# Graph attention: transposed one-hots from broadcast indices, flags inside the factors' matmul, and sums in one block

## The chip, the cores and the metric

The kernel runs on one core of one Trainium2 chip. The metric is the device time of one execution, in microseconds. Before the change it was 1943.66 us, the median of 3 runs (1941.41 to 1946.81).

## What is computed

A graph network over 1250 nodes of 512 features and 40000 edges, sorted by destination. It has two layers: an attention layer (GATv2, 8 heads of 64) with a feed-forward part, and an edge-convolution layer with batch normalisation; layer norms stand between them. The change touches the attention alone:

```python
xl = (x @ Wl).reshape(-1, HEADS, C)
xr = (x @ Wr).reshape(-1, HEADS, C)
h = jax.nn.leaky_relu(xl[src] + xr[dst], NEG_SLOPE)
e = jnp.einsum('ehc,hc->eh', h, att)
m = jax.ops.segment_max(e, dst, num_segments=N_NODES)
ex = jnp.exp(e - m[dst])
denom = jax.ops.segment_sum(ex, dst, num_segments=N_NODES)
alpha = ex / (denom[dst] + 1e-16)
msg = alpha[..., None] * xl[src]
out = jax.ops.segment_sum(msg, dst, num_segments=N_NODES)
```

## The kernel before

The edges are padded so that each group of 256 (CE) has destinations in one window of 64 rows (WD); there are 176 groups (NG). Four lanes, each a quarter of the list, are worked side by side: iteration i of 44 (NB) takes group i of every lane, 1024 edges in eight tiles (u = 0 to 7) of 128, two for each lane.

The program has one instruction stream for each engine; the order in each is written out by hand, and semaphores join them. One iteration of the attention loop:

- **POOL** issues eight indirect DMAs (L484), one a tile, that gather xl[src] into a ring of 24 tiles, so three iterations. `go_ahead(i, u)` holds them back: u = 0 to 3 of iteration i wait for the sums of group u of iteration i-3, u = 4 and 5 for units 1 and 3 of iteration i-1, u = 6 and 7 for its transposed weights and its first scores.
- **PE**, `sums_of_rows(i, n)`, eight units: unit n adds xl[src] and xr[dst], transposed (features on partitions), for lane n % 4 and feature half n // 4, in a bank of PSUM. Four transposes bring the gathered rows (L1333); two matmuls (L1341) multiply xr of the window (`xr_now`) by `ot`, the one-hot of the destinations with rows of the window on partitions. Three banks (Z_BANKS) go round.
- **ACT**, `leaky(i, n)` (L581), turns a unit into the activation zr and frees its bank.
- **PE**, `scores(i, 0)` and `scores(i, 1)` (L1352, L1356), multiplies by the attention vector and adds the linear part. Its end, sc_done, is what DVE waits for.
- **DVE**, `running_max(i)`, scans the scores forwards and backwards with a table `pen` that restarts at a new destination (L991, L993), subtracts the maximum (L995), and makes the factors `dlt` and `ind` (L999 to L1003) by which the sum of a destination is rescaled that goes over from the group before. `build_onehot(i + 3)` (L981) makes the one-hot of the destinations with edges on partitions, twice side by side. `weigh_rows(i)` (L1012), four operations, multiplies the gathered rows by their weights in place. `add_windows(i)` rescales the running window (L1025, L1026) and adds the new sums (L1028), which PE must have finished.
- **ACT** exponentiates (`weights`, L586), copies the transposed weights (L591), exponentiates the factors (`rescale`, L598), stores finished windows (`keep_window`, L604) and copies xr of the next window to `xr_now` (`stage_rows`, L575).
- **PE**, one iteration behind: `weights_T(i-1)` (L1364), `rescale(i-1)` (L1373, and L1374 that adds a flag for groups that begin with a new destination), and `sum_by_dst(i-1, j)` (L1386), which multiplies the one-hot by the weighed rows, two matmuls for each tile of lane j.
- **SP** brings the `pen` rows (L331), four small DMAs an iteration.

`ot` comes from `onehot`: PE transposes four tiles at a time (`onehot_T(i+1, hf)`, L1321) into the same three banks, in a round of ten with the eight units, and ACT casts the result out (`transposed_onehot`, L569). PE's order in an iteration is: units 0 to 3, onehot_T(.., 0), weights_T, rescale, scores(.., 0), units 4 and 5, sums of lanes 0 and 1, units 6 and 7, onehot_T(.., 1), sums of lanes 2 and 3, scores(.., 1). ACT's is: leaky 0 and 1, weights, leaky 2, weights_by_edge, rescale, leaky 3, the cast of onehot_T(.., 0), four windows, then leaky 4 to 7 with one stage_rows behind each, and the second cast.

## Time and profile before

| | us |
|---|---|
| median of the 3 runs | 1943.66 |
| profiled execution | 1943.15 |
| its span | 1941.4 |
| PE busy in the span | 1615.3 (83%) |
| DVE busy | 1014.1 (52%) |
| ACT busy | 854.5 (44%) |
| POOL busy | 834.0 (43%) |

The attention loop takes about 121 to 820 us of the span. Behind it come the feed-forward part, the second layer's edge stage and its dense part. In a timeline line the first number is when a group of like instructions starts, the second how long it lasts; the bracket gives how long the engine had been idle and who ended that. "issue" means that the profile shows nothing waited for, "remote" that the signal came from something it can't name. A busy PE may be a PE whose matmuls' ends are modelled. Spans of POOL are the time in which it makes the descriptors of a gather; the data move later.

### The profile page before, as it was taken

What the parts mean: (1) busy time and instruction counts of PE and PEld (TensorE: products, weight loads), DVE (VectorE), ACT (ScalarE), POOL (GpSimd) and SP (SyncE); (2) the same over time, 40 slices, a digit from 0 to 9 for tenths busy, and PEclk for the clock granted to TensorE, in tenths of its full rate; (3) what the DMA queues carried; (4) which work ended last, traced back from release to release, by engine and by line L of the source; (5) the groups of instructions that cost most, each with busy time, mean ns of one, the idle gap of its engine ahead of it and who ended that gap; (6) DMA issues with size and microseconds to landing.
All of it is one profiled execution on the core that took longest, in us unless ns stands there. A gap on an engine that the chain in (4) does not pass through costs nothing.

```text
span 1941.4 us, 31970 instructions
## 1 busy us (share of the span) xinstructions
PE 1615.3 (83%) x10190; PEld 961.4 (50%) x10190; DVE 1014.1 (52%) x1973; ACT 854.5 (44%) x1901; POOL 834.0 (43%) x751
## 2 busy tenths in 40 slices
PE   5857999999999999819999987777777777788995
PEld 2435666666666666614444644344344343444543
DVE  5514777666777667664000146566565665563205
ACT  2225666656666666514011115455454454443313
POOL 3034777776777767220000005555555555550000
PEclk9978999999999999959999998989998999889997
DMA  9553555555555555550000057666666666661001
GB/s 317 144 154 103 144 144 143 146 145 148 144 143 144 149 153 142 169 163 13 0 0 0 0 135 207 198 181 189 181 185 176 171 178 176 172 173 31 1 0 53
DMA packets 130159, 253.26 MB, mean 130 GB/s; under 512 B 63396, under 2 KB 70284, under 8 KB 129290
## 3 DMA queue, kind: packets, MB, share of 16 engines
q0 software_dynamic: 56864, 188.89, 34.8%
q1 hardware_dynamic: 72778, 61.86, 11.0%
q8 instruction: 84, 1.38, 0.3%
q14 instruction: 81, 0.66, 0.1%
q10 hardware_dynamic: 352, 0.48, 0.1%
HBM read 232.48 MB, written 18.74 MB: 129 GB/s over the span
## 4 chain that ended last, share of the span: by engine, by line
PE 64%; another core or an unknown queue 12%; DVE 8%; ACT 6%; issue 5%; DMA 3%; DVEq 1%; SPq 1%; POOL 0%; ACTq 0%; POOLq 0%
PE ps L1386 9%; PE ps L1497 8%; PE ps L1478 7%; PE ps L1465 7%; PE ps L1507 6%; PE ps L1333 4%; PE ps L1341 4%; PE ps L1352 3%; PE ps L1558 3%; PE ps L1544 3%; PE ps L1310 2%; PE ps L1487 2%; ACT rows L689 2%; ACT zr L581 2%
## 5 line engine op out<-in xcount | busy, mean ns | idle before, releaser
L504 POOL DMA_INDIRECT rows<-x_tab,src_idx x352 | 340.3, 967 | 567.3 <-DMA x_tab<-vrow 313.1
L484 POOL DMA_INDIRECT gat<-xl_tab,src_idx x352 | 459.6, 1306 | 285.4 <-issue 92.3
L1158 DVE TENSOR_TENSOR rows<-rows,ps 128x512 f32<-128x512 f32 x352 | 240.8, 685 | 220.0 <-remote 109.7
L1507 PE MATMUL ps<-rows,onehot 128*64 128x256 f32 x1408 | 226.9, 430 | 125.4 <-ACT rows L689 99.7
L581 ACT ACTIVATE zr<-ps 128x512 f32<-128x512 f32 x352 | 204.8, 594 | 198.8 <-PE ps L1341 175.2
L689 ACT ACTIVATE rows<-rows 128x512 f32<-128x512 f32 x352 | 222.3, 632 | 67.0 <-DVE rows L1158 48.2
L1333 PE MATMUL ps<-ident_r,gat_r 128*128 128x128 f32 x1408 | 184.5, 248 | 46.9 <-issue 18.7
L1507 PEld LDWEIGHTS ps<-rows,onehot 128*64 128x64 f32 x1408 | 85.5, 146 | 247.8 <-ACT rows L689 121.5
L1012 DVE TENSOR_TENSOR gat<-gat 128x1024 f32<-128x1024 f32 x176 | 203.5, 1218 | 3.1 <-ACT gat L591 2.5
L1333 PEld LDWEIGHTS ps<-ident_r,gat_r 128*128 128x128 f32 x1408 | 147.6, 142 | 103.5 <-issue 58.7
L1386 PE MATMUL ps<-gat,onehot 128*64 128x260 f32 x1408 | 175.1, 391 | 1.2 <-DVE gat L1012 1.2
L676 ACT CAST eaT<-ps 128x256 fp32r<-128x256 f32 x176 | 65.6, 373 | 240.2 <-remote 129.6
L1341 PE MATMUL ps<-ot,xr_now 128*128 128x256 f32 x704 | 168.7, 321 | 2.1 <-issue 2.0
L1497 PE MATMUL ps<-We_hi,eaT 128*128 128x512 f32 x352 | 162.6, 462 | 0.0
L1497 PE MATMUL ps<-We_lo,eaT 128*128 128x512 f32 x352 | 148.1, 421 | 0.0
L1465 PE MATMUL ps<-hT,W_sb 128*128 128x512 f32 (+1 forms) x384 | 137.8, 518 | 1.7 <-ACT hT L542 1.7
L1478 PE MATMUL ps<-W_sb,hid 128*128 128x512 f32 (+1 forms) x320 | 137.8, 592 | 0.0
L1352 PE MATMUL ps<-zr,att_pad 128*32 128x256 f32 x1408 | 125.0, 396 | 8.8 <-ACT zr L581 8.2
L1386 PEld LDWEIGHTS ps<-gat,onehot 128*64 128x64 f32 x1408 | 94.5, 137 | 50.6 <-issue 2.4
L1028 DVE TENSOR_TENSOR cur<-cur,ps 128x1040 f32<-128x1040 f32 x43 | 53.3, 1238 | 121.1 <-PE ps L1386 121.1
L575 ACT CAST xr_now<-xr_tab 128x512 fp32r x176 | 107.9, 613 | 8.3 <-issue 6.1
L660 ACT ACTIVATE hid<-ps,par 128x512 f32<-128x512 f32 (+1 forms) x48 | 29.0, 611 | 184.7 <-PE ps L1465 184.7
(264 smaller groups left out, 2083.7 us busy)
## 6 DMA issues: line engine op xcount, KB each, us to landing
ea_g<-ea_pad SPq DMA_DIRECT2D x176, 64.0 KB
ea_pad<-in_edge_attr_dram SPq DMA_DIRECT2D x1, 10000.0 KB, 33.5
gat<-xl_tab,src_idx POOLq DMA_INDIRECT x352
rows<-x_tab,src_idx POOLq DMA_INDIRECT x352
W_sb<-in_L_gnn_W_dram SPq DMA_DIRECT2D x4, 1024.0 KB, 9.1
W_sb<-in_L_gnn_W_dram SPq DMA_DIRECT2D x16, 256.0 KB, 5.2
pen<-pen_tab SPq DMA_DIRECT2D x176, 8.0 KB
xl_tab<-xl_sb SPq DMA_DIRECT2D x10, 264.0 KB, 2.3
```

Of the source, the lines that this page charges most:

```text
L484: g.indirect_dma_start(out=gat[:, ring_of(i, u), :], out_offset=None, in_=xl_tab[:, :], in_offset=bass.IndirectOffsetOnAxis(ap=src_idx[:, ...
L504: g.indirect_dma_start(out=rows2[:, t % RING, :], out_offset=None, in_=x2_tab[:, :], in_offset=bass.IndirectOffsetOnAxis(ap=src_idx[:, t:t ...
L581: a.activation(zr[:, j, 2 * cp:2 * cp + 2, :].rearrange("p c e -> p (c e)"), ps[:, at % Z_BANKS, :], ACT.Relu).then_inc(S["unit_done"], 1)
L689: a.activation(rows2[:, t % RING, :], rows2[:, t % RING, :], ACT.Relu).then_inc(S["m2_ready"], 1)
L1158: v.tensor_tensor(rows2[:, t % RING, :], rows2[:, t % RING, :], ps[:, pr_bank[t % 4], :], ALU.add).then_inc(S["t_ready"], 1)
L1333: tm.matmul(ps[:, at % Z_BANKS, c2 * CE + k * P:c2 * CE + (k + 1) * P].bitcast(FR), gat_r[:, ring_of(i, 2 * j + k), cp * HW + c2 * P:cp * ...
L1341: m = tm.matmul(ps[:, at % Z_BANKS, c2 * CE:(c2 + 1) * CE], xr_now[:, j, c * P:(c + 1) * P], ot[:, i % 2, j * CE:(j + 1) * CE], start=Fals ...
L1386: m = tm.matmul(ps[b * WD:(b + 1) * WD, 4 + j, 0:SW], onehot[:, i % 4, u, b * WD:(b + 1) * WD].bitcast(F32), gat[:, ring_of(i, u), b * HW: ...
L1465: m = tm.matmul(ps[:, f1_bank[n % 4], 0:w], W1_sb[:, c, f * P:(f + 1) * P], hT[:, c, ch * D:ch * D + w], start=(c == 0), stop=(c == FC - 1))
L1478: m = tm.matmul(ps[0:r, 4 + t % 2, :], hid[:, f, (t - 4 * ch) * P:(t - 4 * ch) * P + r], W2_sb[:, f, :], start=(f == 0), stop=(f == F1 // ...
L1497: m = tm.matmul(ps[:, pr_bank[t % 4], :], eaT[:, G % 2, k * P:(k + 1) * P], tab[:], start=(part == 0), stop=(part == 1))
L1507: m = tm.matmul(ps[b * WD:(b + 1) * WD, SUM_BANK[G % 3], 0:SB], onehot2[:, G % 4, k, :], rows2[:, t % RING, b * SB:(b + 1) * SB], start=(k ...
```

## The change

- The destinations relative to their window, `rel`, are stored in a DRAM table `rel_tab` (once, before the loop, ahead of the first gather). In each iteration SP broadcasts four of its rows to all partitions (`destinations(i)`, four DMAs of 128 x 1 KB), and DVE compares them with the partition's row number, in place, in one tensor_scalar of 128x1024 (`onehot_T(i + 2)`, behind `weigh_rows(i)`). PE's L1321 and ACT's L569 go. PE's units wait for `ot_ready`.
- `onehot` loses its second copy: L981 writes 128x512 instead of 128x1024.
- The flags of new destinations come in as a third block of `lane_head` and a scalar in the operation of L1000, so the matmul L1374 goes. A few operations are added before the loop.
- PE does units 4 to 7 one behind the other and then the four sums in a block. ACT does leaky 4 to 7 and then the four stage_rows.
- Some semaphores are merged; units are numbered 8i + n.

The core of the diff:

```diff
-UNITS = [("z", 0), ("z", 1), ("z", 2), ("z", 3), ("ot", 0), ("z", 4), ("z", 5), ("z", 6), ("z", 7), ("ot", 1)]
...
-        pen_tab = dram("pen_tab", [NG, CE])
+        pen_tab, rel_tab = dram("pen_tab", [NG, CE]), dram("rel_tab", [NG, CE])
...
-        onehot = view(z_hT, "onehot", [P, 4, BT, 2 * WD], FR)
-        assert 4 * BT * 2 * WD <= FC * NP
-        ot = view(z_ot, "ot", [P, 2, LANES * CE], FR)
+        onehot = view(z_hT, "onehot", [P, 4, BT, WD])
+        assert 4 * BT * WD <= FC * NP
+        ot, rel_all = view(z_ot, "ot", [P, 2, LANES * CE], FR), view(z_ot, "rel_all", [P, 2, LANES * CE])
...
+        def unit(i, n):
+            return 2 * LANES * i + n
...
-            sp.wait_ge(S["pen_tab_in"], 32)
+            sp.wait_ge(S["pen_ready"], 2)
+            for b in range(2):
+                sp.dma_start(rel_tab[b * HG:(b + 1) * HG, :], rel[:, b, :]).then_inc(S["pen_tab_in"], 16)
+            sp.wait_ge(S["pen_tab_in"], 64)
+            sp.wait_ge(S["spread_p"], 3)
             sp.wait_ge(S["cur_zero"], 2)
+
+            def destinations(i):
+                for j in range(LANES):
+                    sp.dma_start(rel_all[:, i % 2, j * CE:(j + 1) * CE],
+                                 rel_tab[NB * j + i, :].partition_broadcast(P)).then_inc(rel_in[i % 2], 16)
+
+            for s in range(2):
+                sp.wait_ge(xr_moved[s], 64 * NT // 2)
+            destinations(0)
+            destinations(1)
             for i in range(NB):
+                if i >= 2:
+                    sp.wait_ge(S["unit_ready"], unit(i - 1, 0))
+                    destinations(i)
...
-            pool.wait_ge(S["pen_tab_in"], 32)
+            pool.wait_ge(S["pen_tab_in"], 64)
...
-            def transposed_onehot(i, hf):
-                n = unit["ot", i, hf]
-                act.wait_ge(S["unit_ready"], n + 1)
-                a.copy(ot[:, i % 2, hf * D:(hf + 1) * D], ps[:, n % Z_BANKS, :]).then_inc(S["unit_done"], 1)
...
-                if more:
-                    transposed_onehot(i + 1, 0)
                 if i > 1:
                     for j in range(LANES):
                         keep_window(i - 2, j)
                 for j in range(LANES):
                     if z:
                         leaky(i, LANES + j)
+                for j in range(LANES):
                     if more:
                         stage_rows(i + 1, j)
-                if more:
-                    transposed_onehot(i + 1, 1)
...
+                v.scalar_tensor_tensor(rel[:], win[:].unsqueeze(2).broadcast_to([HG, 2, CE]), -float(WD), lst_f[:, :, 0, :],
+                                       ALU.mult, ALU.add).then_inc(S["pen_ready"], 1)
...
-                v.tensor_copy(d1_lane[:], ps[:, 6, 0:NB])
-                link(v.tensor_copy(still_lane[:], ps[:, 6, WD:WD + NB]))
+                v.tensor_copy(still_lane[:], ps[:, 6, WD:WD + NB])
+                v.tensor_scalar(fresh_lane[:], ps[:, 6, 2 * WD:2 * WD + NB], fresh_row[:, 0:1], None, ALU.mult)
+                link(v.tensor_scalar(d1_lane[:], ps[:, 6, 0:NB], 5.0, None, ALU.add))
+                link(v.tensor_scalar(cols[:, 14:15], fresh_row[:], -1.0, 1.0, ALU.mult, ALU.add))
+                link(v.tensor_scalar(d1_lane[:], d1_lane[:], cols[:, 14:15], -5.0, ALU.mult, ALU.add))
...
-                                iota2[:].unsqueeze(1).unsqueeze(1).broadcast_to([P, LANES, 2, 2 * WD]),
-                                d.unsqueeze(3).broadcast_to([P, LANES, 2, 2 * WD]), ALU.is_equal).then_inc(S["o_ready"], 1)
+                                iota[:, 0:WD].unsqueeze(1).unsqueeze(1).broadcast_to([P, LANES, 2, WD]),
+                                d.unsqueeze(3).broadcast_to([P, LANES, 2, WD]), ALU.is_equal).then_inc(S["o_ready"], 1)
+
+            def onehot_T(i):
+
+                dve.wait_ge(rel_in[i % 2], 64 * (i // 2 + 1))
+                v.tensor_scalar(ot[:, i % 2, :], rel_all[:, i % 2, :], row_of[:, 0:1], None, ALU.is_equal).then_inc(S["ot_ready"], 1)
...
-                link(v.tensor_tensor(tiny[:, 1:2], before, top[:, 0:1], ALU.subtract))
+                link(v.scalar_tensor_tensor(tiny[:, 1:2], before, fresh_lane[:, i:i + 1], top[:, 0:1], ALU.add, ALU.subtract))
...
+            onehot_T(0)
             build_onehot(0)
+            onehot_T(1)
             build_onehot(1)
             build_onehot(2)
...
                 weigh_rows(i)
+                if i + 2 < NB:
+                    onehot_T(i + 2)
...
-            def onehot_T(i, hf):
-
-                n = unit["ot", i, hf]
-                pe.wait_ge(S["o_ready"], i + 1)
-                need(pe, S["unit_done"], n - Z_BANKS + 1)
-                for q in range(BT // 2):
-                    m = tm.matmul(ps[:, n % Z_BANKS, q * P:(q + 1) * P].bitcast(FR), onehot[:, i % 4, hf * BT // 2 + q, :], ident_r[:],
-                                  start=True, stop=True, is_transpose=True)
-                m.then_inc(S["unit_ready"], 1)
...
-                    pe.wait_ge(S["unit_done"], unit["ot", i, j // 2] + 1)
+                    pe.wait_ge(S["ot_ready"], i + 1)
...
-                tm.matmul(o, ind[:], dlt[:], start=True, stop=False)
-                tm.matmul(o, ones[0:1, :], fresh[:, i::NB].unsqueeze(2).broadcast_to([1, LANES, HB]), start=False,
-                          stop=True).then_inc(S["f_p"], 1)
+                tm.matmul(o, ind[:], dlt[:], start=True, stop=True).then_inc(S["f_p"], 1)
...
-            onehot_T(0, 0)
-            onehot_T(0, 1)
             for i in range(NB + 1):
-                z, more = i < NB, i + 1 < NB
+                z = i < NB
                 if z:
                     for n in range(LANES):
                         sums_of_rows(i, n)
-                if more:
-                    onehot_T(i + 1, 0)
                 if i:
                     weights_T(i - 1)
                     if i > 1:
...
                 if z:
                     scores(i, 0)
                 if z:
-                    sums_of_rows(i, 4)
-                    sums_of_rows(i, 5)
+                    for n in range(LANES, 2 * LANES):
+                        sums_of_rows(i, n)
                 if i:
-                    sum_by_dst(i - 1, 0)
-                    sum_by_dst(i - 1, 1)
-                if z:
-                    sums_of_rows(i, 6)
-                    sums_of_rows(i, 7)
-                if more:
-                    onehot_T(i + 1, 1)
-                if i:
-                    sum_by_dst(i - 1, 2)
-                    sum_by_dst(i - 1, 3)
```

## Rows read from the trace of the kernel before

**Rows 1.** windows: us, busy PE, PEld, DVE, ACT, POOL; clock, DMA share, GB/s:
```profile
300.00:790.00 490.00, 450.01 (x4560) 322.86 (x4558) 341.42 (x485) 308.21 (x707) 342.51 (x257) 1.00 0.54 145
...
599.70:606.50 6.80, 6.08 (x75) 4.53 (x75) 2.24 (x4) 3.46 (x7) 3.81 (x4) 1.00 0.71 194
606.50:608.50 2.00, 1.55 (x16) 1.41 (x14) 1.93 (x7) 1.20 (x5) 1.36 (x2) 1.00 0.05 19
```

**Rows 2.** what DVE waited for before L991 (us, times):
```profile
  remote: 63.3, 36
```

**Rows 3.** timeline of PE: start us, us, instructions [idle before <-releaser]:
```profile
603.19 0.62 PE L1356 MATMUL ps<-ident,gat 128*8 128x128 f32 x16
...
605.35 0.38 PE L1333 MATMUL ps<-ident_r,gat_r 128*128 128x128 f32 x3 [0.72 <-issue]
...
608.01 0.36 PE L1364 MATMUL ps<-ident_r,wex_r 128*128 128x128 f32 x2 [0.45 <-ACT wex L586]
...
608.54 0.39 PE L1374 MATMUL ps<-fresh,ones 1*128 1x16 f32 x2
...
612.05 1.97 PE L1386 MATMUL ps<-gat,onehot 128*64 128x260 f32 x16
...
615.23 0.45 PE L1321 MATMUL ps<-ident_r,onehot 128*128 128x128 f32 x4
```

**Rows 4.** timeline of DVE, the same stretch:
```profile
605.58 0.74 DVE L991 TENSOR_TENSOR_SCAN fwd<-pen,fwd,ps 128x256 f32<-128x256 f32 x1 [1.77 <-remote]
...
608.07 1.22 DVE L981 TENSOR_TENSOR onehot<-iota,drel 128x1024 fp32r<-128x1024 f32 x1
609.21 4.62 DVE L1012 TENSOR_TENSOR gat<-gat 128x1024 f32<-128x1024 f32 x4
...
613.84 1.22 DVE L1026 TENSOR_TENSOR cur<-cur,fac 128x1024 f32<-128x1024 f32 x1
...
620.83 0.75 DVE L991 TENSOR_TENSOR_SCAN fwd<-pen,fwd,ps 128x256 f32<-128x256 f32 x1 [1.76 <-remote]
```

**Rows 5.** timeline of POOL, the same stretch:
```profile
603.55 0.95 POOL L484 DMA_INDIRECT gat<-xl_tab,src_idx  x1 [0.30 <-issue]
606.83 0.98 POOL L484 DMA_INDIRECT gat<-xl_tab,src_idx  x1 [2.34 <-PE ps L1341]
608.11 2.00 POOL L484 DMA_INDIRECT gat<-xl_tab,src_idx  x1 [0.30 <-issue]
...
614.97 0.95 POOL L484 DMA_INDIRECT gat<-xl_tab,src_idx  x1 [0.30 <-issue]
```

**Rows 6.** timeline of DVE, around the exception:
```profile
498.96 0.75 DVE L991 TENSOR_TENSOR_SCAN fwd<-pen,fwd,ps 128x256 f32<-128x256 f32 x1 [1.76 <-remote]
...
512.77 0.75 DVE L991 TENSOR_TENSOR_SCAN fwd<-pen,fwd,ps 128x256 f32<-128x256 f32 x1 [0.36 <-PE ps L1356]
...
529.47 0.75 DVE L991 TENSOR_TENSOR_SCAN fwd<-pen,fwd,ps 128x256 f32<-128x256 f32 x1 [2.50 <-remote]
```

**Rows 7.** timeline of POOL, first and last gather before the loop; before the exception:
```profile
121.20 0.97 POOL L484 DMA_INDIRECT gat<-xl_tab,src_idx  x1 [70.78 <-DMA pen_tab<-peq]
...
150.17 0.95 POOL L484 DMA_INDIRECT gat<-xl_tab,src_idx  x1 [0.30 <-issue]
...
510.89 0.95 POOL L484 DMA_INDIRECT gat<-xl_tab,src_idx  x1 [0.33 <-issue]
```

**Rows 8.** timeline of ACT, at the end of the first gathers:
```profile
155.11 0.60 ACT L581 ACTIVATE zr<-ps 128x512 f32<-128x512 f32 x1 [16.32 <-remote]
```

**Rows 9.** groups by line: busy us, mean ns of one | idle before:
```profile
L968 DVE TENSOR_TENSOR xr_lo<-ps,xr_hi 128x512 fp32r<-128x512 f32 x10 | 6.9, 690 | 14.8 <-ACT xr_hi L563 14.8
...
L1119 DVE TENSOR_SCALAR rows<-x_sb,cols 128x4096 f32<-128x4096 f32 x1 | 2.4, 2350 | 0.0
...
L1119 DVE TENSOR_SCALAR rows<-x_sb,cols 128x512 f32<-128x512 f32 x2 | 1.0, 481 | 0.0
```

**Rows 10.** timeline of SP's queue, the two table stores:
```profile
117.67 0.93 SPq L324 DMA_DIRECT2D pen_tab<-peq  x2
```

More of the change, by code:

```diff
@@ L175, in gnn_kernel @@
         att_bc = put(rp, "att_bc", [P, D])
+        rel = view(rp[0], "rel", [HG, 2, CE])
         lst_i = put(rp, "lst_i", [HG, 2, 2, CE], I32)
@@ L255, in gnn_kernel @@
         pen_in = [sem(f"pen_in{i}") for i in range(2)]
+        rel_in = [sem(f"rel_in{i}") for i in range(2)]
         ea_in = [sem(f"ea_in{i}") for i in range(4)]
@@ L267, in gnn_kernel @@
         block = ctx.enter_context(nc.Block())
-        unit = {("ot", 0, 0): 0, ("ot", 0, 1): 1}
-        for i in range(NB):
-            for what in UNITS:
-                if what[0] == "z" or i + 1 < NB:
-                    unit[what[0], i + (what[0] == "ot"), what[1]] = len(unit)
+        def unit(i, n):
+            return 2 * LANES * i + n
         def tile_of(i, u):
@@ L334, in _ @@
             sp.wait_ge(S["xr_staged"], NG)
-            sp.wait_ge(S["unit_ready"], len(unit))
+            sp.wait_ge(S["unit_ready"], unit(NB, 0))
             for c in range(FC):
@@ L778, in window_columns @@
             def window_columns():
-                dve.wait_ge(S["gcol_in"], 10)
+                dve.wait_ge(S["gcol_in"], 11)
                 link(v.tensor_copy(gcol[:], gcol_i[:]))
+                link(v.tensor_scalar(gcol_i[:], gcol_i[:], WD - 1, None, ALU.bitwise_and))
+                v.tensor_copy(row_of[:], gcol_i[:, 0:1])
                 dve.wait_ge(S["spread_p"], 1)
@@ L903, in lane_masks @@
             def lane_masks():
-                dve.wait_ge(S["gcol_in"], 10)
-                v.tensor_tensor(lane_head[:, 0, :], lane_head[:, 0, :], lane_head[:, 1, :], ALU.add)
+                dve.wait_ge(S["gcol_in"], 11)
+                v.tensor_reduce(fresh_row[:], lane_head[:, 2, 0::HB], AX, ALU.add)
+                link(v.tensor_tensor(lane_head[:, 0, :], lane_head[:, 0, :], lane_head[:, 1, :], ALU.add))
+                v.tensor_tensor(lane_head[:, 0, :], lane_head[:, 0, :], lane_head[:, 2, :], ALU.add)
                 link(v.tensor_reduce(half_sum[:], half_of[:], AX, ALU.add))
@@ L1276, in lane_tables @@
             def lane_tables():
-                pe.wait_ge(S["seam_rows"], 1)
-                for k, row in enumerate((dfirst, still)):
+                pe.wait_ge(S["rows_ready"], 3)
+                for k, row in enumerate((dfirst, still, fresh)):
                     for j in range(LANES):
```

51 lines of the change are left out of this document (26 added, 25 removed).

## The prediction

> **What bounds the kernel now.** I read the page first. The profiled execution took 1943.15 us with a span of 1941.4, so 1.75 us lie around it; the median of the runs, 1943.66, stands 0.5 us above that execution. All that I add up below is a difference, made on 1943.15 and then moved by this 0.5. The change touches the attention loop alone (44 iterations between 121 and 820 us) and what prepares it. In the windows view of 300 to 790 us no engine is full: PE is busy 450.01 of 490 us, POOL 342.51, DVE 341.42, ACT 308.21, the DMA engines 0.54 [rows 1]. So PE is nearest to the bound, and 40 us are missing from it, 1.24 us for each of some 32 iterations.
>
> The place where they are missing shows in the timelines. The scan of the maxima, L991, starts an iteration on DVE; it began at 605.58 and 620.83 [rows 4], a period of 15.25 us. PE's last score matmuls (L1356), which it waits for, were recorded until 603.81, and DVE sat idle for 1.77 us more, released by "remote"; PE itself stopped in the middle of a unit of the next iteration and went on at 605.35 after 0.72 us with no cause that the profile sees [rows 3, 4]. The view of that line counts 36 such waits in 44 iterations, 63.3 us together [rows 2]. ACT has the same thing once, and far larger: 16.32 us, "remote", ending at 155.11 [rows 8], after POOL had issued the first 24 gathers back to back, from 121.20 to 150.17 + 0.95 [rows 7]. So a signal of PE seems to arrive late while POOL issues gathers quickly. In the loop POOL issues eight per iteration: 606.83 (0.98), 608.11 (2.00), then two of about that length, then four of 0.95 from 614.97 on, 0.30 apart; the last quick one of the burst before began at 603.55 [rows 5]. The next gather begins only 3.28 us after that, because its go-ahead is the second unit of the next iteration, which is held too. Hence the loop seems closed through POOL: the last quick gather ends at 604.50, PE and DVE go on about 1.05 us later (605.55), unit 1 is ready, POOL starts at 606.83. Two exceptions support it. At 512.77 the scan waited only 0.36 us: three quick gathers, the last at 510.89, stood before it instead of four. The scan after that was at 529.47, with 2.50 us of waiting, and the period before it 16.70; the two periods (498.96 to 512.77, and that one) make 30.5, twice 15.25 [rows 6, 7]. What is gained on one side of POOL's chain came back.
>
> **PE's part of the change.** Per iteration the eight transposes of L1321 go (two groups of 0.45 to 0.46 us, the second at 615.23) and the flag matmul L1374 (0.39, the start of which lies under the group before) [rows 3]. The first L1321 group is cover: after it PE waited 0.45 us for ACT's exponentials before L1364 at 608.01 [rows 3]. Taken away, the wait grows by the same amount: nothing. Of L1374's 0.39 I keep 0.3, since scores(0) next waits for ACT, whose factors also come 0.3 earlier. The second L1321 group, in front of the last two sums, is no cover for anything: 0.3 to 0.46 saved. Putting units 4 to 7 together lets PE run on unit 4 to 6 while ACT copies windows; unit 7 needs the bank of unit 4, whose activation moves forward by ACT's missing cast and the 0.3. I cost the new order at nothing. Sum: PE's chain is 0.75 us an iteration shorter, with bounds 0.3 and 1.1.
>
> **ACT's part.** Two casts go; ACT is the least loaded [rows 1] and only its first half is on the path, as counted above. The four copies of rows now stand behind the four activations; they must end before the next iteration's first unit, some 2 us after PE's sums, and are costed at nothing. If that cover failed, one copy, about as long as a tensor_tensor of 128x512 on DVE (0.69 [rows 9]), would be late: 0.7.
>
> **DVE's part.** build_onehot (L981) makes half the elements. It took 1.22 us for 128x1024 [rows 4]; 128x512 with two tensors costs 0.690 (L968) [rows 9]: 0.5 saved. The new onehot_T is a tensor_scalar of 128x1024; L1119 took 481 ns for 512 columns and 2350 for 4096 [rows 9], 0.52 us per thousand, so 0.75; at most what L981 took, 1.22. The flag as a third operand at L1000 adds about 0.06. Net +0.2 to +0.8 us of an engine that sits idle 1.77 us before the scan and as long before its last addition: nothing by itself. onehot_T waits for its broadcasts with L1025, L1026 and L1028 queued behind it, and PE's next factors behind these; but the four transfers are asked for when PE has finished the units of the iteration two before, a whole period ahead, so I cost the wait at nothing.
>
> **POOL's part, which decides.** A gather issued while DVE works on a tensor_tensor from SBUF takes about 2 us instead of 0.95: the one at 608.11 lies beside L981 (608.07 to 609.29) and ended 0.9 us after it [rows 4, 5]. Read so, every gather that starts inside such an operation ends about 0.95 after its end. From the first gather of an iteration (606.83 = 0) before: DVE's weigh_rows (L1012, four pieces of 1.14) starts at 2.38, and ends 6.92; L1026 runs 7.01 to 8.23; the quick gather at 614.97 starts at 8.14, in L1026's last 0.1 us, and took 0.95 [rows 4, 5]; the last quick one starts at 11.97 (603.55 one period on). After: weigh_rows starts at 1.9; the second gather (1.28) ends at 2.85; the third (3.15) meets the second piece and ends at 5.12; the fourth (5.42) meets the last piece, which ends at 6.44, and ends at 7.39; onehot_T runs to 7.2 and L1026 from 7.3 to 8.5; the fifth gather starts at 7.69, now fully inside L1026, and ends at 9.45, where it ended at 9.09 before. So the last quick one starts at 12.3: +0.36. If onehot_T takes 1.22 instead, the fifth starts ahead of L1026, takes 0.95 and the last starts 0.45 sooner: -0.45. But only three gathers of the burst are then quick, not four. The hold after a burst grows with its number (1.05 us after four; after 24, from 151.12 to 155.11, 4.0 us [rows 7, 8]), 0.15 us for each gather: -0.15 to -0.2. I take +0.36 - 0.2 = +0.15 per iteration, bounds -0.6 and +0.4. Over the 41 iterations with gathers: +6.2 us. In the last two, without gathers, PE's 0.75 counts: -1.5.
>
> POOL's go-aheads move too: the quick gathers wait for sums of groups 0 to 3. The first two were summed from 612.05 for 1.97 us [rows 3]; in one block behind units 6 and 7 they are done about 0.9 later, near 613.9, while the gather that asks for the first starts at 614.97 [rows 5]: still 0.8 of slack, costed at nothing.
>
> **SP and the DMA engines.** Four broadcasts of 128 packets of 1 KB per iteration are added, some 512 KB beside the 2.2 MB that are moved in 15.25 us at 145 GB/s [rows 1]. The DMA engines are busy 0.71 during and after the quick gathers and 0.05 in the 2 us behind that [rows 1]. At that busiest stretch's 194 GB/s the 0.5 MB take 2.7 us, and they are asked for near 613, just ahead of the burst. In the forecast this costs nothing, since no one waits for those gathers for most of a period; it is the rival below. SP runs only the pens behind them, which are asked for a period ahead. Before the loop, two more table stores stand ahead of the first gather, which waited for the other two [rows 7]; two of them took SP 0.93 us [rows 10]. The first onehot_T (broadcast, then 0.75) is ready before the first two gathers have landed. I take +1, bounds 0 and +3.
>
> **Sum:** 6.2 - 1.5 + 1 = +5.7; 1943.15 + 5.7 = 1948.9, against the median 1949.
>
> **Rivals.**
> A, the forecast: POOL's chain paces the loop. With its bounds, 1936 to 1960.
> B, PE's own chain sets the time: the hold is a fixed delay behind PE's last signal, or a burst of three no longer causes it. For it: the period of 13.81 with three quick gathers [rows 6, 7]. Against it: the two periods that summed to twice the usual. If the delay is fixed, each of 43 iterations gives 0.75: -32 + 1, 1913. If it disappears, the period falls to POOL's eight gathers and pauses, 12.3 + 0.95 + 0.3, about 13.55: 41 x -1.7 + 1, 1875. The Trainium skill, page "SBUF — State Buffer", section "Who interferes with whom", says that "PE and ACT never wait on anyone"; by that rule the delay could not come from POOL's work, and the time would be B's first. The rows speak against a free PE, since it stood still 0.72 us with nothing awaited [rows 3].
> C, slower: the new work lies in POOL's way. One more gather per iteration takes 2.0 us instead of 0.95, or the burst's data, 2.7 us of broadcasts fuller, lengthens the hold by as much: +1.0 x 41 + 1, 1986. It decides as soon as onehot_T itself holds the gathers back, or the hold ends with the transfers rather than with POOL's issues; at 606.5 the DMA engines do fall silent, 1.1 us after the release [rows 1], which leaves that open. The same page and section of the Trainium skill have a tensor_scalar of this kind shut GpSimd out for its whole length, whoever issues first; no row of this loop has one of that size beside a gather.
> D, the change does not hide: onehot_T waits for its broadcasts. The lead is a period; a wait of 1 us in each iteration would give C's 1986. It is 0.02 and counted with C.
>
> **How the numbers follow.** A 0.46, B 0.28 (0.21 at 1913, 0.07 at 1875), C with D 0.26. I predict A's 1949. The range runs from 1908 to 1988: it takes in A, B's first case and C's price, and leaves out the rest of B and the tails of C. A measurement of this kernel tells 0.3%, 5.8 us, from no change. A lies within it with 0.45, is faster with 0.15 and slower with 0.40; B is faster and C slower whole: faster 0.28 + 0.07 = 0.35, same 0.21, slower 0.26 + 0.18 = 0.44.
>
> **What would show it.** Right: scans 15.2 to 15.7 us apart and still "remote"; PE's busy time down by 1 us an iteration and its idle time up; the fifth gather of an iteration at about 1.8 us. B: the distance of the scans at 14.5 or 13.5 and PE free of pauses. C: gathers beside onehot_T at over 1.7 us, or the release moved away from POOL's last gather by a us or more. Wrong in any case, if onehot_T shows a wait on its broadcast, or PE one on the copied rows.

## The result, and the profile after

The changed kernel takes 1987.91 us (median of 8 runs, 1980.45 to 1992.47), the kernel before, measured beside it, 1947.42 (8 runs, 1941.41 to 1954.27): ratio 1.0205, 95% interval 1.0182 to 1.0228. Ratios, here and below, are of runs in the fast state; one of the four runs of e2 below, 2035.95 us, was in the slow one and does not count. The profiled execution took 1983.76 us. Of the page, the span, the engines' busy time and the gathers, which answer to the table and to [rows 5] (columns: busy us, mean ns of one | idle before, and what ended most of it):

```profile
span 1982.0 us, 31165 instructions
...
PE 1615.8 (82%) x9760; PEld 944.0 (48%) x9760; DVE 1023.2 (52%) x2024; ACT 838.7 (42%) x1813; POOL 764.0 (39%) x752
...
L500 POOL DMA_INDIRECT gat<-xl_tab,src_idx x352 | 390.1, 1108 | 388.2 <-PE ps L1398 115.4
```

PE is as busy as before (1615.8 us against 1615.3), though 430 of its matmuls are gone. A gather became shorter, 1108 ns against a mean of 1306 before, and the largest part of what POOL waits (115.4 of 388.2 us) is now for PE's sums; before, it was issue time, for which the profile shows no cause (92.3 of 285.4). The wait for the scores, which answers to [rows 2], counts

```profile
  remote: 97.1, 39
```

against 63.3 us and 36 times. The windows view of the same stretch as [rows 1], and of two neighbouring periods from scan to scan (columns as there: busy PE, PEld, DVE, ACT, POOL; granted clock of TensorE; DMA share; GB/s):

```profile
300.00:790.00 490.00, 430.20 (x4025) 293.48 (x4021) 326.91 (x483) 279.97 (x604) 272.52 (x244) 0.92 0.61 171
724.89:741.57 16.68, 14.54 (x132) 9.81 (x132) 10.82 (x16) 9.41 (x20) 8.47 (x8) 0.90 0.60 167
741.57:756.85 15.28, 13.27 (x136) 9.29 (x134) 10.82 (x17) 9.04 (x20) 9.03 (x8) 1.00 0.64 177
```

The clock is the surprise: 0.92 in the loop, 1.00 before. One period took 16.68 us with 0.90 of the clock granted, the next 15.28 with all of it. In the 39 periods from the third scan to the 42nd, 24 have less than the full clock (before: one); they take 16.55 us on average, the other 15 take 15.41, against 15.23 before. (15.41 - 15.23) x 15 + (16.55 - 15.23) x 24 = 34 us, and the loop from the first scan to the last did grow from 653.6 to 687.1 us. The first scan is where it was (160.98 against 161.02); the other 7 of the 40.6 us of span lie behind the loop (1134.0 us from the last scan on, 1126.8 before), in instructions that did not change; a second profile of the changed kernel (label c_after, below) has 1129.9 there.

PE in these two periods, answering to [rows 3]:

```profile
724.74 0.27 PE L1346 MATMUL ps<-ident_r,gat_r 128*128 128x128 f32 x1 [0.49 <-issue]
...
727.32 0.36 PE L1377 MATMUL ps<-ident_r,wex_r 128*128 128x128 f32 x2 [0.88 <-ACT wex L597]
...
728.05 2.59 PE L1365 MATMUL ps<-zr,att_pad 128*32 128x256 f32 x16
...
733.80 3.73 PE L1398 MATMUL ps<-gat,onehot 128*64 128x260 f32 x32
...
741.38 0.46 PE L1346 MATMUL ps<-ident_r,gat_r 128*128 128x128 f32 x4 [0.70 <-issue]
...
744.01 0.36 PE L1377 MATMUL ps<-ident_r,wex_r 128*128 128x128 f32 x2 [0.87 <-ACT wex L597]
...
744.73 1.75 PE L1365 MATMUL ps<-zr,att_pad 128*32 128x256 f32 x16
...
749.09 3.73 PE L1398 MATMUL ps<-gat,onehot 128*64 128x260 f32 x32
```

Where the clock is full (1.00 granted from 744 to 747 us), scores(i, 0) take 1.75 us; in the period before they take 2.59, and the clock granted from 728 to 731 us is 0.64, so for part of that time it was at its lower level, 1.2 GHz. In front of the fall PE had stood still for 0.22 and 0.49 us around 724 us and for 0.88 us before the weights. From its release at 741.38 to the start of the sums it needs 7.71 us at full clock and 9.06 in the period before; the kernel before took 6.70 (605.35 to 612.05). POOL, answering to [rows 5]:

```profile
739.47 0.95 POOL L500 DMA_INDIRECT gat<-xl_tab,src_idx  x1 [0.30 <-issue]
742.48 1.33 POOL L500 DMA_INDIRECT gat<-xl_tab,src_idx  x1 [2.06 <-PE ps L1354]
744.11 0.95 POOL L500 DMA_INDIRECT gat<-xl_tab,src_idx  x1 [0.31 <-issue]
745.37 1.43 POOL L500 DMA_INDIRECT gat<-xl_tab,src_idx  x1 [0.31 <-issue]
747.70 1.37 POOL L500 DMA_INDIRECT gat<-xl_tab,src_idx  x1 [0.90 <-PE ps L1365]
750.99 1.10 POOL L500 DMA_INDIRECT gat<-xl_tab,src_idx  x1 [1.93 <-PE ps L1398]
...
754.90 0.95 POOL L500 DMA_INDIRECT gat<-xl_tab,src_idx  x1 [0.30 <-issue]
```

The gather of 750.99 waited 1.93 us for PE's first sum, which starts at 749.09; the last quick one ends at 755.85, and the scan starts at 756.85, 1.00 later. DVE, answering to [rows 4]:

```profile
741.57 0.75 DVE L1010 TENSOR_TENSOR_SCAN fwd<-pen,fwd,ps 128x256 f32<-128x256 f32 x1 [2.52 <-remote]
...
749.30 0.74 DVE L1002 TENSOR_SCALAR ot<-rel_all,row_of 128x1024 fp32r<-128x1024 f32 x1
...
756.85 0.75 DVE L1010 TENSOR_TENSOR_SCAN fwd<-pen,fwd,ps 128x256 f32<-128x256 f32 x1 [2.50 <-remote]
```

onehot_T takes 0.74 us and waits for nothing in the loop. PE waits for no copied row either: in front of each of its pauses around a scan, ACT's last copy (L586) had ended 2.8 us or more before PE went on.

So the ring is closed in another way than before: release, units, scores, units 4 to 7, first sum, four quick gathers, release. At full clock it is as long as POOL's old one: in the kernel before the first quick gather came 9.62 us after PE's release (605.35 to 614.97), here 9.61 (741.38 to 750.99). It comes 1.90 us after the start of the sums wherever POOL waits for them (1.90 or 1.91 in 38 iterations of the changed kernel), and 0.80 of that lies between the recorded end of the second sum (750.19) and the gather. Before, it came 2.92 after (612.05), so 1.02 us were free, and the block starts 1.01 us later. At half clock it starts 2.36 later (9.06 against 6.70), and 15.25 + 2.36 - 1.02 = 16.6 is the long period.

### The profile page after: what moved, and what is told of

It is laid out like the page before. It is cut to its first block, busy times and chain, and to the rows that moved or that the text cites. A ratio compares the mean times of both kernels' runs of the same rounds, so it can differ in the third digit from the quotient of the medians.

```text
span 1982.0 us, 31165 instructions
## 1 busy us (share of the span) xinstructions
PE 1615.8 (82%) x9760; PEld 944.0 (48%) x9760; DVE 1023.2 (52%) x2024; ACT 838.7 (42%) x1813; POOL 764.0 (39%) x752
## 3 DMA queue, kind: packets, MB, share of 16 engines
q1 hardware_dynamic: 98320, 85.12, 15.3%
## 4 chain that ended last, share of the span: by engine, by line
PE 60%; another core or an unknown queue 16%; DVE 10%; ACT 6%; issue 4%; DMA 3%; DVEq 1%; SPq 1%; ACTq 0%; POOL 0%; POOLq 0%
PE ps L1398 9%; PE ps L1497 7%; PE ps L1478 7%; PE ps L1465 7%; PE ps L1507 6%; PE ps L1365 4%; PE ps L1346 3%; PE ps L1544 3%; PE ps L1558 3%; PE ps L1354 3%; PE ps L1333 2%; PE ps L1487 2%; ACT rows L695 2%; DVE fwd L1010 2%
## 5 line engine op out<-in xcount | busy, mean ns | idle before, releaser
L500 POOL DMA_INDIRECT gat<-xl_tab,src_idx x352 | 390.1, 1108 | 388.2 <-PE ps L1398 115.4
L592 ACT ACTIVATE zr<-ps 128x512 f32<-128x512 f32 x352 | 200.7, 595 | 241.9 <-PE ps L1354 179.3
L1346 PE MATMUL ps<-ident_r,gat_r 128*128 128x128 f32 x1408 | 189.8, 256 | 56.0 <-issue 20.0
L1346 PEld LDWEIGHTS ps<-ident_r,gat_r 128*128 128x128 f32 x1408 | 153.3, 146 | 114.7 <-issue 86.1
L1354 PE MATMUL ps<-ot,xr_now 128*128 128x256 f32 x704 | 176.6, 331 | 15.6 <-issue 15.5
L1398 PE MATMUL ps<-gat,onehot 128*64 128x260 f32 x1408 | 166.9, 391 | 1.4 <-DVE gat L1031 1.4
L1365 PE MATMUL ps<-zr,att_pad 128*32 128x256 f32 x1408 | 147.3, 451 | 6.9 <-ACT gat L602 2.6
L1398 PEld LDWEIGHTS ps<-gat,onehot 128*64 128x64 f32 x1408 | 99.0, 139 | 54.9 <-issue 3.6
L1354 PEld LDWEIGHTS ps<-ot,xr_now 128*128 128x128 f32 x704 | 112.6, 199 | 16.0 <-issue 15.6
L586 ACT CAST xr_now<-xr_tab 128x512 fp32r x176 | 108.9, 619 | 13.8 <-issue 8.5
```

What stands on the lines that cost most here:

```text
L500: g.indirect_dma_start(out=gat[:, ring_of(i, u), :], out_offset=None, in_=xl_tab[:, :], in_offset=bass.IndirectOffsetOnAxis(ap=src_idx[:, ...
L1346: tm.matmul(ps[:, at % Z_BANKS, c2 * CE + k * P:c2 * CE + (k + 1) * P].bitcast(FR), gat_r[:, ring_of(i, 2 * j + k), cp * HW + c2 * P:cp * ...
L1354: m = tm.matmul(ps[:, at % Z_BANKS, c2 * CE:(c2 + 1) * CE], xr_now[:, j, c * P:(c + 1) * P], ot[:, i % 2, j * CE:(j + 1) * CE], start=Fals ...
L1365: m = tm.matmul(ps[32 * j:32 * (j + 1), MISC, 0:CE], att_pad[:, c, :], zr[:, j, c, :], start=(c == 0), stop=False)
L1398: m = tm.matmul(ps[b * WD:(b + 1) * WD, 4 + j, 0:SW], onehot[:, i % 4, u, :], gat[:, ring_of(i, u), b * HW:b * HW + SW], start=(u % 2 == 0 ...
```

## The experiments

The variants ran on three chips, each beside the kernel before: e1 to e4 on the first (its median there 1961.12 us), e5 to e7 and c_after on the second (1946.83), e8 to e11 on the third (1960.01). The changed kernel itself did not run on the first and third, so what stands there is compared with it across chips, by the ratios. "Full clock" periods are those from scan to scan, of the 39 from the third scan on, with a granted clock of 1.00. Theories: **S**, the place of the sums delays the quick gathers; **K**, TensorE's granted clock falls since PE idles more; **D**, the broadcasts' data; **H**, PE's signals are held until about a microsecond after POOL's last gather; **F**, the delay of the scores' signal is a fixed time behind PE.

### The changed kernel again (c_after)

> The changed kernel itself, on the chip of this call, for its ratio and its clock there. All theories: 1.02 of before.

1.0223 (1.0178 to 1.0268) on the second chip. 12 of the 39 periods have the full clock.

### The order of the change alone, on the kernel before (e3_before_block)

```diff
                 if z:
-                    sums_of_rows(i, 4)
-                    sums_of_rows(i, 5)
-                if i:
-                    sum_by_dst(i - 1, 0)
-                    sum_by_dst(i - 1, 1)
-                if z:
-                    sums_of_rows(i, 6)
-                    sums_of_rows(i, 7)
+                    for n in range(LANES, 2 * LANES):
+                        sums_of_rows(i, n)
                 if more:
                     onehot_T(i + 1, 1)
                 if i:
-                    sum_by_dst(i - 1, 2)
-                    sum_by_dst(i - 1, 3)
+                    for j in range(LANES):
+                        sum_by_dst(i - 1, j)
```

> The kernel before with one part of the change alone: PE does units 4 to 7, then the second group of transposed one-hots, then the four sums in one block. Theory S: the first sum ends 1.6 us later than before (613.0 becomes 614.7 in the iteration that begins at 605.6), the first quick gather starts at about 615.4 instead of 614.97, +0.4 us in 41 iterations, +17: about 1964. Theory K: the two groups of transposes are still there, the clock stays at 1.00, no change: 1947. Theory D: no broadcast, no change.

1.0378 (1.0340 to 1.0415): S had asked for 0.4 us an iteration and a steady clock; it is 1.3 us, and the clock fell although both groups of transposes were there. PE and POOL in one iteration:

```profile
603.21 3.73 PE L1386 MATMUL ps<-gat,onehot 128*64 128x260 f32 x32
```

```profile
605.11 0.96 POOL L484 DMA_INDIRECT gat<-xl_tab,src_idx  x1 [1.68 <-PE ps L1386]
```

The first quick gather starts 1.90 us behind the start of the sums, as in the changed kernel (749.09 to 750.99; 733.80 to 735.70 too). In the kernel before it was 2.92 behind (612.05 to 614.97) and waited for no one [rows 3, 5]. Behind PE's release (594.20 to 603.21, 9.01 us, against 6.70) the sums start later than in the kernel before by two units (1.27 us), L1321 (0.46), and the 0.17 and 0.26 us that unit 7 and L1321 wait for ACT, whose activations alternate with the copies of rows here: 2.2 of the 2.3 us. Less the 1.02 that were free that is 1.3, and the periods at full clock are 16.54 us, 1.3 more than before; 27 of 39 have less than the full clock. The block of sums is a loss of its own, and it brings the lower clock with it. My expectation had counted 1.6 us and 1.2 of it as free.

### The change without its order (e1_split_order)

```diff
-                if z:
-                    for n in range(LANES, 2 * LANES):
-                        sums_of_rows(i, n)
-                if i:
-                    for j in range(LANES):
-                        sum_by_dst(i - 1, j)
+                for h in (0, 2):
+                    if z:
+                        sums_of_rows(i, LANES + h)
+                        sums_of_rows(i, LANES + h + 1)
+                    if i:
+                        sum_by_dst(i - 1, h)
+                        sum_by_dst(i - 1, h + 1)
```

> The changed kernel with one part undone: PE again does units 4 and 5, the sums of lanes 0 and 1, units 6 and 7, the sums of lanes 2 and 3; everything else of the change stays. Times to compare with: before about 1947, after about 1988. Theory S (the place of the sums: the quick gathers wait for the first sum, PE is held until about 1 us after them): the first sum ends some 1.3 us earlier in an iteration, POOL's wait for it goes, periods of the scan fall from 15.3 (full clock) to 13.5 to 14.5, time 1905 to 1940. Theory K (only TensorE's granted clock, which falls because PE idles more at the start of an iteration): the idle time there stays, so the half-clock stretches stay, time 1975 to 1990. Theory D (the broadcasts' data lengthen the hold): 1980 to 1995.

0.9910 (0.9875 to 0.9945), 1945.79 us. Full-clock periods fell to 14.5 us, as S said. Its range of 1905 to 1940 was meant beside 1947, which is 0.978 to 0.996, so the ratio lies inside it, though the 1945.79 us of this chip do not. 15 of 39 periods still miss the full clock. What DVE waits for before the scan, and POOL in one iteration:

```profile
  PE ps L1369: 82.7, 36
  remote: 14.4, 6
```

```profile
591.08 1.20 POOL L500 DMA_INDIRECT gat<-xl_tab,src_idx  x1 [1.07 <-PE ps L1365]
594.35 0.95 POOL L500 DMA_INDIRECT gat<-xl_tab,src_idx  x1 [2.07 <-PE ps L1398]
...
597.63 0.95 POOL L500 DMA_INDIRECT gat<-xl_tab,src_idx  x1 [1.07 <-PE ps L1398]
598.89 0.96 POOL L500 DMA_INDIRECT gat<-xl_tab,src_idx  x1 [0.31 <-issue]
```

The gather of 591.08 and the first quick one of 594.35 still wait, but the last one ends at 599.85. So of the parts: the order costs some 3% (1.0205 against 0.9910), the rest of the change gains almost 1%. Its most frequent period is 14.38 us, 0.85 below the 15.23 of the kernel before; the block of sums takes that back.

### Idle matmuls where the transposes were (e2_filler), and inside the hold (e8_fill_hold)

```diff
+            def filler(i):
+                pe.wait_ge(S["unit_done"], unit(i, 1) + 1)
+                for q in range(BT // 2):
+                    tm.matmul(ps[:, unit(i, LANES) % Z_BANKS, q * P:(q + 1) * P].bitcast(FR), ident_r[:], ident_r[:], start=True, stop=True, is_transpose=True)
...
                 if i:
+                    if z:
+                        filler(i)
                     weights_T(i - 1)
```

e8 has eight of them, in a sums' bank that DVE has read, between `sums_of_rows(i, 1)` and `sums_of_rows(i, 2)`.

> The changed kernel with four idle transposes of the identity put back on PE where the first group of transposed one-hots stood (before the weights are transposed), into the bank of the next unit; nobody reads them. Theory K: PE's idle stretch there shrinks from 0.88 to about 0.45 us, the stretches at half clock (granted clock 0.90 or 0.80 in most iterations) go, and their 25 to 33 us with them: 1953 to 1963. Theory S and theory D: no change, within 0.3% of 1988.

> The changed kernel with eight idle transposes of the identity (about 0.8 us) on PE between units 1 and 2 of each iteration, where PE otherwise stands still while its signals are held; nobody reads them. Theory K2 (the granted clock falls because PE idles around the scan, not before the weights): the half-clock stretches in the loop, 106 us in the changed kernel, fall below 40, the periods are all near 15.3: 1.005 to 1.012 of before. Theory N (filling does not help, since PE does the filling before the hold and stands still after it): 1.02 or more.

e2: 1.0223 (1.0175 to 1.0272), so none of the 25 to 33 us that K had asked for. Its four runs spread from 2001.41 to 2035.95 us, and the profiled one took 2021.5, so the ratio says little more. Its timeline of PE:

```profile
618.09 0.67 PE L1423 MATMUL ps<-ident_r 128*128 128x128 f32 x4
618.79 0.49 PE L1377 MATMUL ps<-ident_r,wex_r 128*128 128x128 f32 x2
...
633.19 0.22 PE L1346 MATMUL ps<-ident_r,gat_r 128*128 128x128 f32 x1 [0.94 <-issue]
```

The wait before L1377 is gone (0.12 us on average, 0.83 in the changed kernel), but PE stood still 0.94 us at 633.19, and 34 of 39 periods have less than the full clock, more than without the filler: that wait does not explain the clock, and K in its first form falls. e8: 1.0132 (1.0088 to 1.0176), between its two expectations. Eight transposes lie behind the hold rather than in it, and PE stands still as long as before in the 3 us before a scan (0.95 us on average, 0.88 in the changed kernel); what they shorten is the wait before the weights (0.37 us instead of 0.83):

```profile
610.02 0.50 PE L1354 MATMUL ps<-ot,xr_now 128*128 128x256 f32 x2 [0.78 <-issue]
610.36 0.80 PE L1423 MATMUL ps<-ident_r 128*128 128x128 f32 x8
```

15 of 39 periods instead of 27 (c_after) miss the full clock, 76 us of the loop are at half clock instead of 106 (K had asked for less than 40), and the time is 0.9% better, on another chip, with a full-clock period as long as ever (15.48). What the clock costs can be read from the periods. Which of PE's pauses lowers it, this pair does not settle: e8 did not shorten the one around the scan, which it was meant to fill.

### No broadcasts in the loop (e4_rel_once, e11_last_rel_once)

```diff
-                    destinations(i)
...
-                v.tensor_scalar(ot[:, i % 2, :], rel_all[:, i % 2, :], row_of[:, 0:1], None, ALU.is_equal).then_inc(S["ot_ready"], 1)
+                v.tensor_scalar(ot[:, i % 2, :], rel_one[:, i % 2, :], row_of[:, 0:1], None, ALU.is_equal).then_inc(S["ot_ready"], 1)
```

> The changed kernel without the broadcasts inside the loop: the destinations of the first two iterations are brought once into a buffer of their own and compared again in every iteration (the destinations of later iterations are left out, so the attention sums wrong rows; the work of every engine stays). 0.5 MB less per iteration. Theory D: the hold shortens by up to 1 us an iteration, 1945 to 1965. Theories S and K: within 0.3% of 1988.

> The changed kernel with the fourth quick gather behind the last scores, and without the broadcasts inside the loop (the destinations of the first two iterations are compared again in every iteration, those of the others are left out). Theory D (the broadcasts' data cost time): 0.960 to 0.975 of before, against 0.9825 with them. Theory H alone: 0.98 to 0.985, the same.

Both kernels leave out the destinations from the third iteration on; their sums are of wrong rows. e4: 1.0289 (1.0256 to 1.0322). e11: 0.9812 (0.9771 to 0.9854) where e7 below, the same kernel with the broadcasts, has 0.9825. The windows of 300 to 790 us, e4 and e11:

```profile
300.00:790.00 490.00, 442.33 (x3828) 304.75 (x3828) 314.88 (x464) 272.51 (x579) 268.80 (x232) 0.82 0.48 131
```

```profile
300.00:790.00 490.00, 442.70 (x4458) 310.82 (x4458) 368.11 (x542) 305.37 (x674) 328.99 (x259) 0.98 0.57 156
```

The DMA engines are at 0.48 instead of 0.61 in e4, and nothing is gained: D falls. In e4 only 2 of 39 periods have the full clock; most are 17.0 to 17.1 us long, one behind the other, so that the stretch at half clock comes back at the same place of each. The missing broadcasts are not needed for that: e2, with them and on the same chip, has periods of 17.0 to 17.1 us too (26 of 39 in both). Whether the changed kernel itself would fall into this step on that chip was not tried.

### Loosened go-aheads (e5_split_early, e6_block_early)

```diff
-                    pool.wait_ge(S["sum_done"], BT * (i - 3) + 2 * u + 2)
+                    pool.wait_ge(S["sum_done"], BT * (i - 3) + u + 1)
```

e6 has this edit alone, e5 the split order of e1 besides.

> The split order (units 4 and 5, two sums, units 6 and 7, two sums) on the changed kernel, and each of the four quick gathers waits only for the sum of the tile whose place it takes (sum_done of BT(i-3)+u+1 instead of 2u+2), so the burst need not wait for the last two sums. Theory H (PE's signals are held until 0.8 to 1.2 us after POOL's last gather): the last gather then ends about 1.5 us before PE's last score matmul instead of 0.6 after it, the wait before the scan falls from 1.48 to 0.1 us, periods 13.0 to 13.3 us, few stretches at half clock: 0.955 to 0.970 of before. Theory F (the delay is a fixed time behind PE's last signal, whatever POOL does): as with the split order alone, 0.991 of before.

> The changed kernel with its block of sums kept, and only the go-aheads of the quick gathers loosened to the sum of one's own tile. Theory H with S: the first quick gather can start about 0.5 us sooner after the first sum, nothing else binds, so the period at full clock falls by 0.4 to 0.5 us (15.3 to 14.9): 1.005 to 1.015 of before. Theory F: 1.02, as the change.

e6: 1.0096 (1.0060 to 1.0131), full-clock periods 15.09 instead of 15.44: about as H with S had it. e5: 0.9978 (0.9956 to 1.0001), where H had asked for 0.955 to 0.970: a clear miss, and worse than e1. The four gathers came back to back again, mostly 0.30 us apart, their end 0.8 to 1.0 us before most scans, and 30 of 39 periods are 15.1 to 15.3 us long; PE was done 0.8 to 2.3 us before most scans. An earlier burst is not a shorter one.

### The last quick gather behind the scores (e7_last_after_scores)

```diff
-                    pool.wait_ge(S["sum_done"], BT * (i - 3) + 2 * u + 2)
+                    if u == LANES - 1:
+                        pool.wait_ge(S["sc_done"], 2 * (i - 1))
+                    else:
+                        pool.wait_ge(S["sum_done"], BT * (i - 3) + 2 * u + 2)
```

> The changed kernel in which the fourth quick gather waits for PE's last scores instead of the last sum, so it is issued behind the signal that is held. Theory H: the scan follows the third gather by about 1.1 us, 1.25 us sooner than now (wait 1.35 instead of 2.6), then the units' signals are held by the fourth; between 0.99 and 1.01 of before. Theory F: the wait before the scan stays at 2.6 us, 1.02 or, with the gather late, more.

0.9825 (0.9782 to 0.9869), 1913.4 us: faster than either kernel, and than expected. POOL and DVE:

```profile
591.95 1.97 POOL L503 DMA_INDIRECT gat<-xl_tab,src_idx  x1 [0.30 <-issue]
594.22 1.49 POOL L503 DMA_INDIRECT gat<-xl_tab,src_idx  x1 [0.30 <-issue]
596.02 0.96 POOL L503 DMA_INDIRECT gat<-xl_tab,src_idx  x1 [0.30 <-PE ps L1401]
597.28 0.96 POOL L503 DMA_INDIRECT gat<-xl_tab,src_idx  x1 [0.30 <-PE ps L1401]
598.54 0.96 POOL L503 DMA_INDIRECT gat<-xl_tab,src_idx  x1 [0.30 <-issue]
601.20 0.95 POOL L503 DMA_INDIRECT gat<-xl_tab,src_idx  x1 [1.70 <-PE ps L1357]
```

```profile
586.42 0.75 DVE L1013 TENSOR_TENSOR_SCAN fwd<-pen,fwd,ps 128x256 f32<-128x256 f32 x1 [1.05 <-PE ps L1372]
...
594.14 0.75 DVE L1005 TENSOR_SCALAR ot<-rel_all,row_of 128x1024 fp32r<-128x1024 f32 x1
...
600.44 0.75 DVE L1013 TENSOR_TENSOR_SCAN fwd<-pen,fwd,ps 128x256 f32<-128x256 f32 x1 [1.12 <-PE ps L1372]
```

The third quick gather ends at 599.50 and the scan starts at 600.44, 0.94 later; it is 1.12 us of DVE's waiting instead of 2.50. PE's instructions are those of the changed kernel, so F falls: the signal came sooner because a gather was moved. It gave more than I had expected because POOL now has a gather to issue while the units run: the gathers are 0.30 us apart between 587.17 and 599.50, the sum waits for no one, full-clock periods are 14.16 and only 7 of 39 miss the full clock.

### The same edit on the kernel before (e9_before_last)

> The kernel before with one edit: the fourth quick gather waits for PE's last scores instead of the last sum. There POOL's chain has no gaps, so theory H gives back only what the go-ahead is sooner (scores instead of unit 1 of the next iteration, 0.6 us in each of 41 iterations): 0.985 to 0.99 of before, periods 14.6. If moving a gather behind the held signal were a gain of its own, 1.25 us an iteration: 0.975. Theory F: 1.00.

1.0143 (1.0070 to 1.0216), slower, where all had said faster or the same. Three engines around 596 us (POOL, PE, ACT):

```profile
592.88 0.95 POOL L487 DMA_INDIRECT gat<-xl_tab,src_idx  x1 [1.31 <-PE ps L1359]
594.24 0.95 POOL L487 DMA_INDIRECT gat<-xl_tab,src_idx  x1 [0.40 <-issue]
595.69 0.99 POOL L487 DMA_INDIRECT gat<-xl_tab,src_idx  x1 [0.50 <-issue]
597.21 1.60 POOL L487 DMA_INDIRECT gat<-xl_tab,src_idx  x1 [0.53 <-issue]
```

```profile
595.25 0.39 PE L1377 MATMUL ps<-fresh,ones 1*128 1x16 f32 x2
596.78 0.63 PE L1355 MATMUL ps<-zr,att_pad 128*32 128x256 f32 x6 [1.14 <-issue]
```

```profile
596.46 0.27 ACT L594 COPY gat<-ps 128x32 f32<-128x32 f32 x2 [1.46 <-PE ps L1367]
```

The scan hardly waits any more (51.5 us in 22 times, of which 42.37 are the first scan's), but now ACT waits 1.46 us for the transposed weights, which PE had finished at about 595.1, and PE stands 1.14 us behind them. ACT waits so at L594 for 48.1 us in all (0.5 in the kernel before, L591), 28 times for over 0.8. Three quick gathers fall there, 0.40 and 0.50 us apart. The hold is not bound to the scores; it moved to the next signals that come while gathers are issued closely. And H is not exact: ACT goes on at 596.46, inside the third gather, 1.27 us after the end of the second. H told where the delay would leave and not where it would turn up, so its figure of 0.985 to 0.99 was wrong.

The loss lies in the periods without the full clock: the 18 full-clock periods take 14.87 us, less than the 15.23 of the kernel before (H had said 14.6), and the 21 others 16.70. That speaks against the pause around the scan as what alone lowers the clock: here PE stands still only 0.06 us in the 3 us before a scan.

### Both edits (e10_split_last)

> The changed kernel with both edits: PE's sums split two and two as before, and the fourth quick gather behind the last scores. In the kernel with the second edit alone POOL's chain had no gaps (14.0 us), so theory H gives the same here: 0.975 to 0.985 of before. If PE's own chain counted instead, 13.0: 0.95 to 0.96.

0.9792 (0.9732 to 0.9851), 1917.42 us, the best, though not apart from e7 within the intervals. Scans and windows:

```profile
584.51 0.75 DVE L1013 TENSOR_TENSOR_SCAN fwd<-pen,fwd,ps 128x256 f32<-128x256 f32 x1 [1.14 <-PE ps L1372]
...
598.63 0.75 DVE L1013 TENSOR_TENSOR_SCAN fwd<-pen,fwd,ps 128x256 f32<-128x256 f32 x1 [1.16 <-PE ps L1372]
```

```profile
300.00:790.00 490.00, 452.66 (x4468) 309.29 (x4465) 367.75 (x542) 313.15 (x675) 327.85 (x259) 0.98 0.66 189
```

14.12 us from scan to scan, the length of POOL's chain as in e7 (14.0), and a granted clock of 0.98.

## Why the prediction missed

The forecast was 1949 us, no change; measured was 1987.91, 2.05% above the kernel before. That it lies inside the range of 1908 to 1988, by 0.1 us, is luck: the upper end was rival C's price, and C's mechanism did not happen. (A's own bounds were added up wrongly: 41 times -0.6 us gives about 1918 for the lower one, not 1936.)

- **The clock is the step that is missing.** The sum had a term for every engine and none for what TensorE is granted. 24 periods of 16.55 us instead of 15.41 are 27 of the loop's 34 us. "Taken away, the wait grows by the same amount: nothing" was right in time (0.45 us should have become 0.9; 0.87 and 0.88) and not the whole cost of standing still. e3 shows that the block of sums alone brings the lower clock (27 of 39 periods), and e2 that the wait before the weights is not the cause by itself. Which pause of PE does it stays open.
- **"Still 0.8 of slack, costed at nothing"** failed with it. I had put the first sum 0.9 us later, and it was 1.01; what I had at nothing is the way from PE's sum to POOL, 0.80 us from the sum's recorded end to the gather. So the free time was 1.02 us and not 0.8 more than the block took, and 0.01 was left: at full clock that cost nothing, but it left no cover for PE's slow stretches, which therefore went into the period whole, and it hid what POOL had gained. e3 shows the order's price without the rest of the change, 3.8%.
- **POOL's chain, +0.36 an iteration**, had the wrong sign. The gathers became shorter (mean in the loop 1.12 us, 1.33 before): the second took 0.95, since it starts 0.03 us ahead of the halved build_onehot, where I had 1.57. The fifth, which I had inside L1026 at 1.8 us, takes 0.99 on average, as the sums make it start later. e1, with the order undone, gives 14.38 us instead of 15.25. My full-clock period was 15.25 + 0.15 = 15.40 and 15.41 was measured, the right number out of two wrong terms: about -0.85 for everything but the order, which e1 shows, and +0.85 to 1.0 for the sums.
- **The hold** behind POOL's last gather is the mechanism that stood: 36 times before the scan, 1.06 us on average after that gather's end; 39 times and 1.09 us in the changed kernel; e7 moved it with a gather. That three quick gathers hold for 0.15 to 0.2 us less than four was not put to the test: I had three, and the changed kernel has four quick ones.
- **Prices:** onehot_T 0.743 us (predicted 0.75), build_onehot 0.70 (0.69), L1000's new form 0.21 (0.15 + 0.06), no wait on the broadcasts. PE's chain did get shorter, and PE came to the hold earlier: it is done 2.51 us before the scan instead of 1.75 (means of 39). The start of the loop, where I had +1, can't be told: the first scan is at 160.98 us against 161.02, but at 165.53 in c_after.
- **Rival B**, first case, needs a fixed delay: e7 has 1.12 us where the changed kernel has 2.50, so it falls. **Rival C**: the broadcasts cost nothing that e11 could show. onehot_T does hold a gather back (594.22, beside L1005, took 1.49 us instead of 0.95), but the chain had room.

The Trainium skill, page "SBUF — State Buffer", section "Who interferes with whom", has a DVE instruction in a two-port mode, which a tensor_scalar can enter, block GpSimd for the whole instruction when it was issued first, and has a tensor_tensor with both inputs in SBUF contend with GpSimd's reads. The traces agree as to both: a gather that starts inside onehot_T ends 0.82 to 0.83 us after it in e7 (594.89 to 595.71 above), and one that starts inside L981 or L1012 of the kernel before ends 0.82 to 0.83 us after that operation too. Its sentence that PE and ACT never wait on anyone is about ports of the SBUF; what waits in this kernel is a signal of PE, and e7 and e9 show that it follows POOL's gathers.

## What to carry to other kernels

When work is regrouped on an engine, list every wait that points at the moved instructions from outside (here POOL's go-aheads on sum_done) and treat its slack as cover: slack used up costs nothing in the undisturbed iteration and everything in the disturbed ones. The granted clock belongs in the sum as a term of its own where a full engine will stand still longer. And the order of gathers against the signal that everyone waits for is a cheap place to try: one wait, moved, turned 1.0223 into 0.9825 here, while loosening the same waits gave 1.3% (e6) or made it worse (e5). It has to be tried in each kernel: the same edit made the kernel before 1.4% slower (e9).

## What the runs showed of the hardware that was not expected

- Signals of PE reach the other engines late where POOL issues three or four gathers 0.30 to 0.50 us apart, mostly 0.8 to 1.2 us after the last one's end: for the scores' signal in 36 of 43 periods of the kernel before, for the transposed weights in e9. After 24 gathers in a row it was 4.0 us. What holds them, the descriptors' writing or their transfers, is open; taking a sixth of the DMA traffic away (e11: 156 GB/s, e7: 188) changed nothing.
- Stretches at half clock can come back period after period: in e4 up to 15 in a row were 17.0 to 17.1 us long, with the clock at 0.82 in the mean. In e5 and e6 they mostly come in every second period instead. In the changed kernel PE stood still for 0.88 us instead of 0.51 in the 3 us before a scan and for 0.83 instead of 0.47 before the weights (means over the loop), and the granted clock of the loop went from 1.00 to 0.92. No single pause orders the kernels: e9 has 0.06 us before the scan and 21 of 39 periods below the full clock, e2 has 0.12 before the weights and 34. Nor does the idle time as a whole: PE is idle 8% of the time from the third scan on in the kernel before and in e2, with one such period and with 34.
- A gather that starts inside a tensor_tensor of DVE with both inputs in SBUF ends 0.83 us after that operation. The second scan of running_max, which has its inputs in SBUF too, does the same: 0.76 us after it, in 40 iterations of the kernel before.
